# Two-layer graph convolution: reordered loads and products at the head of the support stage

## What was changed

On the loading queues, weight chunks and x tiles alternate (x0, w0, x1, w1, w2, x2, w3), and ScalarE's queue issues halves of three x tiles instead of two. The idle products read a tile that VectorE fills by a memset, in place of the identity, and there are nine ahead of the first transposes instead of seven. VectorE centers the second tile after splitting the first transposed one. On the TensorE the second tile's transposes stand behind the first tile's products by two chunks; the first tile's products with the low weights follow chunk by chunk; the third tile's twelve products run by part (high by high, then the fourth tile's transposes, then high by low, then low by high). One transpose of `adj` rows at the stage's end is cut in two.

```diff
@@ -39,7 +39,7 @@
     PAIRS = NT // 2 - 1
     S = 4
     EPS = 1e-5
-    WARM_UP = 7
+    WARM_UP = 9
     FILL = 3
     HEAD_BLOCKS = 10
 
@@ -178,6 +178,7 @@
         s_x = [sem(f"s_x_in{j}") for j in range(len(X_GROUPS))]
         s_w = [sem(f"s_w_loaded{c}") for c in range(ND)]
         s_ident = sem("s_ident")
+        s_warm = sem("s_warm_operand")
         s_same = sem("s_same_row")
         s_whi = sem("s_w_hi")
         s_wlo = sem("s_w_lo")
@@ -249,11 +250,17 @@
                     sp.dma_start(nat[group(q), par, :].rearrange("b (c j) -> b c j", c=G), adj_src[q, t, :, :, :])\
                       .then_inc(s_nat[par], 16)
 
+            def load_w(c):
+                sp.dma_start(w_raw[:, c * D:(c + 1) * D], weight[c * P:(c + 1) * P, :]).then_inc(s_w[c], 16)
+
             load_x(0, (0, 1))
+            load_w(0)
             load_x(1, (0, 1))
-            for c in range(ND):
-                sp.dma_start(w_raw[:, c * D:(c + 1) * D], weight[c * P:(c + 1) * P, :]).then_inc(s_w[c], 16)
-            for j in range(2, len(X_GROUPS)):
+            load_w(1)
+            load_w(2)
+            load_x(2, (0, 1))
+            load_w(3)
+            for j in range(3, len(X_GROUPS)):
                 load_x(j)
             load_src(0, 0)
             sp.wait_ge(s_wlo, ND)
@@ -432,14 +439,14 @@
                                   (w_hi[:, n], w_lo[:, n]), c == 0, c == ND - 1)
                 ins.then_inc(s_sup, 1)
 
-            def first_pass(t, h, w, chunks, ready=None):
+            def first_pass(t, h, w, chunks, ready=None, last=w_lo):
 
                 for c in chunks:
                     if ready is not None:
                         pe.wait_ge(ready, c + 1)
-                    ins = nc.tensor.matmul(acc[:, SUP[t], :], h[:, t, c * P:(c + 1) * P], w[:, c * D:(c + 1) * D],
+                    ins = nc.tensor.matmul(acc[:, SUP[t], :], h[:, t % 2, c * P:(c + 1) * P], w[:, c * D:(c + 1) * D],
                                            start=c == 0 and h is hT_hi and w is w_hi,
-                                           stop=c == ND - 1 and w is w_lo)
+                                           stop=c == ND - 1 and (h is last or w is last))
                 return ins
 
             def first_supports():
@@ -450,20 +457,23 @@
                 first_pass(0, hT_lo, w_hi, (0,))
                 first_pass(0, hT_hi, w_hi, (1,), s_whi)
                 first_pass(0, hT_lo, w_hi, (1,))
-                pe.wait_ge(s_hThi, 2)
-                first_pass(1, hT_hi, w_hi, (0, 1))
+                transpose_h(1, 1, False)
+                first_pass(0, hT_hi, w_lo, (0, 1), s_wlo)
                 first_pass(0, hT_hi, w_hi, (2,), s_whi)
                 first_pass(0, hT_lo, w_hi, (2,))
-                first_pass(1, hT_hi, w_hi, (2,))
+                pe.wait_ge(s_hThi, 2)
+                first_pass(1, hT_hi, w_hi, (0, 1, 2))
+                first_pass(0, hT_hi, w_lo, (2,), s_wlo)
                 pe.wait_ge(s_hTlo, 2)
                 first_pass(1, hT_lo, w_hi, (0, 1, 2))
+                first_pass(1, hT_hi, w_lo, (0, 1, 2))
                 first_pass(0, hT_hi, w_hi, (3,), s_whi)
                 first_pass(0, hT_lo, w_hi, (3,))
+                first_pass(0, hT_hi, w_lo, (3,), s_wlo).then_inc(s_sup, 1)
+                transpose_h(2, 0)
                 first_pass(1, hT_hi, w_hi, (3,))
                 first_pass(1, hT_lo, w_hi, (3,))
-                first_pass(0, hT_hi, w_lo, range(ND), s_wlo).then_inc(s_sup, 1)
-                transpose_h(2, 0)
-                first_pass(1, hT_hi, w_lo, range(ND)).then_inc(s_sup, 1)
+                first_pass(1, hT_hi, w_lo, (3,)).then_inc(s_sup, 1)
 
             def act_tile(k):
                 return act_hi[:, k, :], act_lo[:, k, :]
@@ -493,18 +503,22 @@
                         ins.then_inc(s_used, 1)
                 ins.then_inc(s_acc, 1)
 
-            pe.wait_ge(s_ident, 4)
-
             def idle_products(n):
                 for _ in range(n):
-                    nc.tensor.matmul(acc[:, SUM, 0:P], ident[:, :], ident[:, :], start=True, stop=True)
-
+                    nc.tensor.matmul(acc[:, SUM, 0:P], part[:, 0:P], part[:, 0:P], start=True, stop=True)
+
+            pe.wait_ge(s_warm, 1)
             idle_products(WARM_UP)
+            pe.wait_ge(s_ident, 4)
             transpose_h(0, 0, False)
             idle_products(FILL)
-            transpose_h(1, 1, False)
             first_supports()
-            support(2, 2, False, between=lambda: transpose_h(3, 1))
+            pe.wait_ge(s_hThi, 3)
+            first_pass(2, hT_hi, w_hi, range(ND), last=hT_lo)
+            transpose_h(3, 1)
+            first_pass(2, hT_hi, w_lo, range(ND), last=hT_lo)
+            pe.wait_ge(s_hTlo, 3)
+            first_pass(2, hT_lo, w_hi, range(ND), last=hT_lo).then_inc(s_sup, 1)
             support(3, 3, False, between=lambda: transpose_h(4, 0))
             with pe.Fori(1, NT // 4 - 1) as i:
                 for e in range(4):
@@ -665,7 +679,7 @@
                 n = slice(c * D, (c + 1) * D)
                 nc.scalar.copy(w_hi[:, n], w_raw[:, n]).then_inc(s_whi, 1)
 
-            for j in range(2):
+            for j in range(3):
                 for q in (2, 3):
                     act.dma_start(res[B * q:B * (q + 1), j, :], x_rows[q, :, j, :]).then_inc(s_x[j], 16)
 
@@ -942,13 +956,15 @@
                     dve.wait_ge(s_x[[g[0] for g in X_GROUPS].index(t)], 16 * G)
                 tile_stats(t, n)
 
+            nc.vector.memset(part[:, 0:P], 1.0).then_inc(s_warm, 1)
             n = 0
-            for t in range(2):
-                layer0_stats(t, n)
-                center(t)
-                n += 2
+            layer0_stats(0, n)
+            center(0)
+            layer0_stats(1, n + 2)
+            split_hT(0, 0)
+            center(1)
             variance(0)
-            split_hT(0, 0)
+            n += 4
             split_weight(0)
             split_weight(1)
             split_hT(1, 1)
@@ -987,8 +1003,8 @@
                 split_support(u - 1)
                 if u in QUARTERS:
                     transpose_rows(0, 0, 0, (G * QUARTERS[u], G * QUARTERS[u] + G))
-                if u == NT - 3:
-                    transpose_rows(1, 1, 0, (0, NT // 2))
+                if u in (NT - 3, NT - 2):
+                    transpose_rows(1, 1, 0, (G * (u - NT + 3), G * (u - NT + 4)))
             transpose_rows(1, 1, 0, (NT // 2, NT))
             split_rest(0)
             split_support(NT - 1)
```

## The computation

```python
def adjacent_mat(a):
    a = a + jnp.eye(a.shape[0], dtype=a.dtype)
    deg = jnp.sum(a, axis=1)
    dinv = jnp.where(deg > 0, deg ** (-0.5), 0.0).astype(a.dtype)
    return dinv[:, None] * a * dinv[None, :]

h = jnp.maximum(_layernorm(x, axis=-1), 0.0)
support = jnp.matmul(h, weight)
x = x + jnp.matmul(adj, support) + bias
h = jnp.maximum(_layernorm(x, axis=-1), 0.0)
x = x + (adj @ adjacent_mat((adj + adj.T) * 0.5)) @ h
```

## Baseline

| | |
|---|---|
| time, median of 3 runs (lowest to highest) | 576.85 us (576.70 to 577.69) |
| time of the profiled execution, its span | 577.14 us, 575.4 us |
| TensorE busy | 569.5 us (99%) |
| VectorE busy | 389.2 us (68%) |
| ScalarE busy | 285.5 us (50%) |
| chain that ended last | TensorE 99% |
| TensorE's waits for another engine, whole span | 1.9 us (start, GpSimd), 0.6 us (VectorE, low part) |
| DMA, whole span | 97.94 MB, mean 170 GB/s |

### Profiler output for the unedited kernel

One profiled execution on the slowest core, in us unless ns is written; L12 is line 12 of the kernel. 1 busy time (PEld: TensorE's weight loads), 2 busy tenths in 40 slices (PEclk: granted clock), 3 DMA queues, 4 the chain that ended last, 5 costly groups with the idle time before them and its releaser, 6 DMA issues.

```text
span 575.4 us, 9553 instructions
## 1 busy us (share of the span) xinstructions
PE 569.5 (99%) x3092; PEld 495.7 (86%) x3092; DVE 389.2 (68%) x507; ACT 285.5 (50%) x861; POOL 53.9 (9%) x58
## 2 busy tenths in 40 slices
PE   8999999999999999999999999999999999999997
PEld 7787888888888888888888888888889999999997
DVE  5888757466466455975645426439599999779772
ACT  4577798577577673442331521226826433333330
POOL 0333511113113111000000000000000000000000
PEclk9999999999999999999999999999999999999999
DMA  7997989766666558799976666622225245442411
GB/s 229 245 197 147 239 233 302 206 177 218 181 185 206 158 161 198 179 240 232 223 192 193 190 194 200 195 88 73 74 91 165 90 150 165 147 146 82 142 38 36
DMA packets 79679, 97.94 MB, mean 170 GB/s; under 512 B 6176, under 2 KB 55328, under 8 KB 77344
## 3 DMA queue, kind: packets, MB, share of 16 engines
q1 hardware_dynamic: 77056, 92.95, 58.0%
q0 software_dynamic: 2304, 4.20, 4.3%
q10 hardware_dynamic: 288, 0.39, 0.2%
HBM read 76.55 MB, written 20.97 MB: 169 GB/s over the span
## 4 chain that ended last, share of the span: by engine, by line
PE 99%; DVE 0%; POOL 0%; issue 0%; ACT 0%; POOLq 0%
PE acc L407 32%; PE acc L409 32%; PE acc L408 32%; PE acc L416 1%; PE acc L440 1%; PE acc L500 1%; PE acc L533 0%; DVE hT_lo L883 0%; ACT hT_hi L624 0%; POOL spare L369 0%; DVE res L1238 0%; POOL spare L365 0%; POOL spare L366 0%; POOLq L369 0%; POOLq L1315 0%
## 5 line engine op out<-in xcount | busy, mean ns | idle before, releaser
L407 PE MATMUL acc<-act_hi,blk_hi 128*128 128x512 f32 (+2 forms) x768 | 275.1, 358 | 0.0
L409 PE MATMUL acc<-act_hi,blk_lo 128*128 128x512 f32 (+2 forms) x768 | 275.0, 358 | 0.0
L408 PE MATMUL acc<-act_lo,blk_hi 128*128 128x512 f32 (+2 forms) x768 | 275.0, 358 | 0.0
L906 DVE TENSOR_TENSOR blk_lo<-tr,blk_hi 128x1024 fp32r<-128x1024 f32 (+2 forms) x79 | 114.3, 1447 | 77.1 <-ACT blk_hi L726 58.1
L409 PEld LDWEIGHTS acc<-act_hi,blk_lo 128*128 128x128 f32 x768 | 145.1, 189 | 21.3
L407 PEld LDWEIGHTS acc<-act_hi,blk_hi 128*128 128x128 f32 x768 | 145.1, 189 | 21.2
L408 PEld LDWEIGHTS acc<-act_lo,blk_hi 128*128 128x128 f32 x768 | 145.1, 189 | 21.1
L643 ACT ACTIVATE blk_hi<-tr 128x128 fp32r<-128x128 f32 x256 | 75.3, 296 | 38.9 <-issue 18.7
L726 ACT CAST blk_hi<-tr 128x1024 fp32r<-128x1024 f32 x32 | 33.7, 1052 | 111.7 <-PE acc L409 98.3
L817 ACT CAST blk_hi<-tr 128x1024 fp32r<-128x1024 f32 x29 | 30.3, 1051 | 45.1 <-PE acc L409 33.5
L643 ACT ACTIVATION_READ_ACCUMULATOR blk_hi<-tr 128x1 f32 x256 | 48.0, 187 | 0.0
(11 more groups left out here) (115 smaller groups left out, 586.7 us busy)
## 6 DMA issues: line engine op xcount, KB each, us to landing
tr<-adj_t_blocks SPq DMA_DIRECT2D x50, 512.0 KB, 4.7
nat<-in_adj_dram SPq DMA_DIRECT2D x64, 256.0 KB, 5.6
adj_t_blocks<-tr SPq DMA_DIRECT2D x16, 1024.0 KB, 3.9
nat<-in_adj_dram SPq DMA_DIRECT2D x128, 128.0 KB, 3.1
late<-adj_t_blocks SPq DMA_DIRECT2D x10, 512.0 KB, 5.1
res<-in_L_gnn_bias_dram POOLq DMA_DIRECT2D x16, 256.0 KB, 10.1
out_dram<-res SPq DMA_DIRECT2D x62, 64.0 KB, 2.9
res<-in_x_dram SPq DMA_DIRECT2D x8, 256.0 KB, 6.6
```

Source lines behind the costliest of these rows:

```text
L407: nc.tensor.matmul(dst, w[0], a[0], start=first, stop=False)
L408: nc.tensor.matmul(dst, w[0], a[1], start=False, stop=False)
L409: return nc.tensor.matmul(dst, w[1], a[0], start=False, stop=last)
L906: nc.vector.tensor_tensor(lo, raw, hi.bitcast(fp32), ALU.subtract).then_inc(s_blo, 1)
```

## A guess before measuring

The prediction took the start of TensorE's dense run as the bound: the fourth tile near 17.95 us against 18.44 gains 0.5 us, perhaps 0.7 with an earlier x tile, taking 576.85 to 576.2 us; range 575.3 to 577.1.

## On the chip

About level: a run takes 0.18% more time than it did.

The change made the kernel slower: 577.73 us against 576.74 us (medians of 22 runs each), a ratio of 1.0018 with a 95% interval of [1.0013, 1.0024], about 1.0 us. The profiled execution after took 578.20 us with a span of 576.4 us (577.14 and 575.4 before), so the two traces differ by as much as the times do; each is of an execution 0.4 to 0.5 us slower than its kernel's median.

What follows compares the result with a forecast made beforehand.

Steps and rivals of the forecast that it cites:

- The early start: TensorE's first product, freed of the second tile's transposes, may start near 7.3 us instead of 7.92.
- The step that failed: Gaps eat the early start; third tile's transposes end near 13.6 us as before, its products start near 14.3, 0.8 earlier.
- The late loads: VectorE waits 0.79 us for the third x tile until 10.96; the last weight chunk loads perhaps 0.9 us later.
- counter-case: Later second x tile and last weight chunk hold up the reordered products by a further 1 us: 577.4 us; slower 0.12.
- The fourth tile 3.65 us behind the third's high part: VectorE's low part keeps this distance; from 13.70 the fourth tile starts near 17.95 us against 18.44, gaining 0.5 us.
- TensorE never waits again before the end: After the first supports TensorE runs dense, so any microsecond removed before that shortens the kernel by as much.

## Afterwards

### Why the prediction was wrong

The forecast was 0.5 to 0.7 us faster, 576.2 us in a range of 575.3 to 577.1; the kernel took 577.73 us, 1.0 us slower than before and outside the range. That it lies within 0.2%, as the forecast gave 0.58 for, follows from the smallness of the change and not from the mechanism.

**The main cause** is the second tile's late place, behind loads that the change made late too: it is centered on VectorE behind the first tile's low part, and transposed on TensorE behind the first tile's products with two weight chunks. Those products wait for the first tile's low part (done at 8.52 us) and for the second weight chunk, split from 8.10 us. ScalarE's split of the second tile waits for the transposes (10.01 instead of 8.27), and the third weight chunk, landed by then, stands behind that split (10.49 instead of 8.81). TensorE's first product with that chunk starts 1.6 us later, and 8.55 us behind it the fourth tile. With this place alone put back the kernel took 576.91 us, a ratio of 1.0004 [0.9995, 1.0013] to the kernel before, where the whole change has 1.0018 [1.0013, 1.0024].

**The second part** is the load order. With the loads alone put back the ratio was 1.0008 [0.9999, 1.0017], with loads and place put back 0.9986 [0.9977, 0.9994]. Beside the kernel with the place alone put back (1.0004), the last figure gives the new loads a cost of 1.8 thousandths, about 1.0 us, once the place is mended; in the changed kernel they cost about 0.6 us (1.0018 - 1.0008), with intervals that overlap. The chain of waits begins at one of these loads: at the second x tile's landing (6.85 us) in the profiled execution, at the second weight chunk's with ScalarE's queue back at two tiles (8.09) or with the first tile's low part moved ahead (7.93). The new loads in the kernel before gave 1.0014 [1.0005, 1.0023]. The rest of the change gains 0.6 to 2.3 thousandths.

That the place is the larger part goes by the middle figures: 2.2 thousandths (1.0008 - 0.9986) against 1.8, each on top of the rest of the change; the intervals do not part the two. Place, loads and the gain of the rest add up to 2.6 thousandths, more than the measured 1.8: the two losses lie in one chain, and together they cost less than their sum, as far as the middle figures go.

Three things stay open. No run parts VectorE's half of the place from TensorE's. How much of the load order's cost is the sync queue's order and how much the two loads on ScalarE's queue is not known: without those two the ratio was 1.0010 [1.0001, 1.0019]. And ScalarE's order is only one way from the second tile to the third chunk: with that chunk split ahead of the tile its products started at 10.14 instead of 11.16, then waited for VectorE's low part of it, and the kernel took 577.49 us, a ratio of 1.0015 [1.0007, 1.0024].

Point by point:

- *The early start.* The first product near 7.3 us was forecast; it started at 6.87. Right in kind, and worth nothing by itself: the first tile's low part and the chunks behind it were not ready.
- *The step that failed:* that the gaps would only eat the early start, so that the third tile's transposes would "end near 13.6 as before". They started at 14.70, and ScalarE took them at 15.33 instead of 13.70. The forecast looked for the gaps in the third x tile, the last weight chunk and the first tile's low weight products. It never followed the work behind the second tile's new place, where its split stands on ScalarE between the second and the third weight chunk.
- *The late loads.* Two were named as late, the third x tile and the last chunk; neither was waited for after the change. The late ones were the second x tile (statistics at 6.87 instead of 4.65), which the forecast had only in its counter-case, at 577.4 us, and the second weight chunk (split from 8.10 us, after a wait of 1.38 us for its load), which it did not name. Of the two loads of the counter-case, which came within 0.4 us of the time, the second x tile did hold up the products in the profiled execution; the last weight chunk did not.
- *The fourth tile 3.65 us behind the third's high part.* Right: 15.92 to 19.57 after. But it was hung on the wrong start, 14.3 instead of 15.92.
- *"TensorE never waits again before the end".* Wrong by 0.4 us. The kernel before had a gap at the stage's end that the view of waits does not show. From the last tile's transposes to the aggregation every trace with the `adj` transpose cut in two has 5.25 us or within 0.01 of it, and both with the whole one 5.64 us; the forecast put nothing down for that cut. That came back to the changed kernel and turned 1.35 us into 0.96 us.

The longest new wait misled as well: TensorE stood 1.22 us for the first tile's low part, but with that low part moved ahead on VectorE the ratio to the kernel before was 1.0020 [1.0011, 1.0030], no better than the change.

### What to carry to other kernels

Where an engine takes its work in a fixed order, moving one producer later moves everything listed behind its consumer on that engine, even work whose data has landed; follow the order of each helper engine through the change, not just the engine that bounds the kernel. A new wait in a trace is a suspect and not a cause: find the row after which the schedule is dense, ask what made that row late, and take that away alone. For an engine whose end times are modelled, read the spacing of its rows beside the view of waits.

### What the runs showed of the hardware

- **The pace of the first matmuls is not fixed by the warm-up.** Four transposes of the first tile took 1.06 us before the change. With the longer warm-up, from about 1.07 us, they took 0.63 us in three executions (they start at 4.96, 4.99 and 5.11) and 0.87 to 1.09 us in five others; four took 0.73 us with the old warm-up and the new loads. ScalarE's first split started between 5.62 and 6.27 us accordingly. The profile's granted clock reads 1.00 in these first stretches, while row spacings change by nearly two (the four transposes run from 5.07 to 5.92 before the change, 0.21 us apart, and from 4.96 to 5.42 after it, 0.115 us apart); there the spacing, and not the reading, tells the pace.
- **The clock fell behind a wait of 1.65 us** with the second x tile loaded first: granted 0.56 on average from 9 to 12 us 0.50 from 10 to 12 and 1.00 again from 13, two products 0.53 and 0.42 us long by their spacing instead of 0.33 and 0.24 where the clock stayed up. In the changed kernel, waits of 0.61 and 1.22 us around a product left it at 1.00. The Trainium skill, "TensorE: Matmul & The Clock Gate", section "Part 1: The HAM clock gate (the "warmup" mystery)", gives TensorE two clocks, 1.2 and 2.4 GHz, the lower one when it idles; the 0.50 granted here is the lower of the two, and the wider spacing agrees.
- **Loads land up to 1.2 us apart in like executions.** With the same order on the sync queue the second x tile's statistics, where they waited for the load, started at 5.67, 5.68, 6.36 and 6.87 us with three tiles on ScalarE's queue, and at 5.81 with two. One profile's start of a tile is a sample; the ratios of many runs decide.
